# A decoder layer: the root of the second norm applied to the cross scores, the weight sums moved within slot 5, and two projections swapped

## The diff under test

The rows of the second norm are now only centred: the mean is subtracted, and the inverse root is left out. It multiplies the cross scores instead, in the instruction that adds the mask, where a constant 1/16 stood; the constant moves into the copy that writes wa_s. The wait for the root moves with it, from the rows of b to the scores of b. In slot 5 `weight_sums` moves from behind the fourth block of scores to in front of the third, and `weight_totals` moves with it. The root of the third norm for sequences 0 to 3 is now taken behind the last rounding chunk, in front of the loop that adds the last bias. The last projection of the self attention stands in front of the first of the cross attention.

```diff
--- before.py
+++ after.py
@@ -446,6 +446,7 @@
             inverse_root(1, 1)
             ternary(1, (2, 3))
 
+            inverse_root(2, 0)
             for b in range(B):
                 if b == B - 1:
                     for n in POOL_LOW:
@@ -456,8 +457,6 @@
                     pool.wait_ge(x3p_ok, 2 * KD)
                 pool.wait_ge(x2_ok, b + 1)
                 pool.tensor_tensor(x_s[:, b, :], x1_s[:, b, :], b2_s[:], ALU.add).then_inc(xb2_ok, 1)
-                if b == HB - 1:
-                    inverse_root(2, 0)
 
 
         @block.scalar
@@ -519,7 +518,7 @@
 
             def weights_out(m):
                 act.wait_ge(wa_p, m + 1)
-                act.copy(wa_s[:, m, :], banks[WA_BANK[m]][:, 0:D]).then_inc(wa_ok, 1)
+                act.activation(wa_s[:, m, :], banks[WA_BANK[m]][:, 0:D], ACT.Copy, scale=D ** -0.5).then_inc(wa_ok, 1)
 
             act.wait_ge(eps_ok, 1)
             act.activation(gelu_s[:], eps_s[:], ACT.Sqrt).then_inc(set_ok, 1)
@@ -903,6 +902,8 @@
                 if b == B - 2:
                     spread(1, 0)
                 row_max(b, 1)
+                if b == TOTALS:
+                    weight_totals()
                 if b >= 2:
                     divide(b - 2)
                 row_max(b, 2)
@@ -914,23 +915,22 @@
                     weight_sum(1, 0)
                 if b >= 2:
                     heads_low(b - 2)
-                if b == TOTALS:
-                    weight_totals()
                 if b == B - 1:
-                    norm_rows(0)
+                    center_rows(0)
                 shift_low(b)
 
 
-            def norm_rows(b):
+            def center_rows(b):
                 after(dve, xtp_ok, b)
-                wait_root(1, b // HB)
-                normalize(xr_s[:], 1, b, xr_ok)
+                dve.wait_ge(mv_ok, HB * (HALVES + b // HB + 1))
+                dve.tensor_scalar(xr_s[:], x1_s[:, b, :], mv[:, 1, b, 0:1], None, ALU.subtract).then_inc(xr_ok, 1)
 
             def cross_max(b):
 
                 dve.wait_ge(s2_ok, b + 1)
                 after(dve, e2_ok, b)
-                dve.scalar_tensor_tensor(sc_s[:], banks[SC][0:S, 0:S2], D ** -0.5, mask_s,
+                wait_root(1, b // HB)
+                dve.scalar_tensor_tensor(sc_s[:], banks[SC][0:S, 0:S2], root[:, 1, 3, b:b + 1], mask_s,
                                          ALU.mult, ALU.add).then_inc(sc_ok, 1)
                 dve.wait_ge(sc_ok, b + 1)
                 dve.tensor_reduce(red_s[:, 0:1], sc_s[:], AX.X, ALU.max, negate=True).then_inc(nm2_ok, 1)
@@ -983,15 +983,15 @@
             residual(B - 3)
             cross_mask()
             divide(B - 2)
-            norm_rows(1)
+            center_rows(1)
             heads_low(B - 2)
             cross_max(0)
             residual(B - 2)
             cross_reciprocal(0)
-            norm_rows(2)
+            center_rows(2)
             divide(B - 1)
             cross_max(1)
-            norm_rows(3)
+            center_rows(3)
             context_low(0)
             heads_low(B - 1)
             cross_reciprocal(1)
@@ -1002,13 +1002,13 @@
             cross_max(2)
             context_low(1)
             cross_reciprocal(2)
-            norm_rows(4)
+            center_rows(4)
             cross_residual(1)
             for b in (3, 4):
                 cross_max(b)
                 if b == 3:
                     context_low(b - 1)
-                norm_rows(b + 2)
+                center_rows(b + 2)
                 cross_reciprocal(b)
                 if b > 3:
                     context_low(b - 1)
@@ -1017,7 +1017,7 @@
                     spread(2, 0)
 
             cross_max(5)
-            norm_rows(7)
+            center_rows(7)
             cross_reciprocal(5)
             context_low(4)
             cross_residual(4)
@@ -1268,6 +1268,8 @@
                     scores_t(b - 1, 1)
                 if b >= 2:
                     values_to_rows(b - 2)
+                if b == TOTALS:
+                    weight_sums()
                 scores(b, 2)
                 if b >= 1:
                     scores_t(b - 1, 2)
@@ -1283,8 +1285,6 @@
                     pe.wait_ge(r1_ok, 8)
                     value_rows(B - 2)
                     value_rows(B - 1)
-                if b == TOTALS:
-                    weight_sums()
                 if b >= 1:
                     values(b - 1, 1)
                 shift_to_columns(b)
@@ -1434,8 +1434,8 @@
             weighted_context(0)
             heads_to_columns(B - 1)
             queries(2)
+            project(B - 1)
             cross_project(0)
-            project(B - 1)
             for b in range(2, B - 1):
                 x_slot(b)
```

## The computation

```python
def _L0_attn_ref(x, w_qkv, b_qkv, w_out, b_out):      # 16 heads of 16, scale 16 ** -0.5
    q, k, v = jnp.split(x @ w_qkv + b_qkv, 3, axis=-1)   # then split into heads
    scores = jnp.where(mask, jnp.einsum('bhid,bhjd->bhij', q, k) * scale, -jnp.inf)
    out = jnp.einsum('bhij,bhjd->bhid', jax.nn.softmax(scores, axis=-1), v)
    return out.transpose(0, 2, 1, 3).reshape(b, n, d) @ w_out + b_out
...
def _L0_xattn_ref(query, key, value, attn_mask, Wq, Wk, Wv):
    q = jnp.einsum('nsd,ed->nse', query, Wq)
    k = jnp.einsum('ntd,ed->nte', key, Wk)
    v = jnp.einsum('ntd,ed->nte', value, Wv)
    dot = jnp.einsum('nse,nte->nst', q, k) / jnp.sqrt(jnp.asarray(D, q.dtype))
    dot = jnp.where(attn_mask == 0, -jnp.inf, dot)
    return jnp.einsum('nst,nte->nse', jax.nn.softmax(dot, axis=-1), v)
...
def _L0_ffn_ref(x, W1, b1, W2, b2):                   # _ternary: round(w / mean|w|) in -1, 0, 1, used as weights
    h = jnp.einsum('bsd,fd->bsf', x, _ternary(W1)) + b1
    return jnp.einsum('bsf,df->bsd', jax.nn.gelu(h, approximate=False), _ternary(W2)) + b2
...
x = x + _L0_attn_ref(_layernorm(x, axis=-1), L0_attn_w_qkv, L0_attn_b_qkv, L0_attn_w_out, L0_attn_b_out)
x = x + _L0_xattn_ref(_layernorm(x, axis=-1), ctx_1024, ctx_1024, mask_SxS2_ik0, L0_xattn_Wq, L0_xattn_Wk, L0_xattn_Wv)
x = x + _L0_ffn_ref(_layernorm(x, axis=-1), L0_ffn_W1, L0_ffn_b1, L0_ffn_W2, L0_ffn_b2)
```

## The kernel as it stood

| | |
|---|---|
| Median of three runs | 157.4 us (156.71 to 160.13) |
| The profiled execution: its time, and its span | 155.99 us, 154.2 us |
| TensorE matmul, busy | 144.7 us, 94% |
| TensorE weight load, busy | 125.3 us, 81% |
| VectorE, busy | 100.7 us, 65% |
| ScalarE, busy | 80.4 us, 52% |
| GpSimd, busy | 74.3 us, 48% |
| Mean granted TensorE clock | 0.988 of full speed |
| TensorE idle for VectorE's xr_s (L749), in all | 3.4 us, once |
| VectorE idle for GpSimd's root (L395), in all | 4.6 us, once |

### Profiler output for the unedited kernel

How to read it: one execution, slowest core, us unless ns; L and a number is a source line. 1 busy time by engine, 2 the same in 40 slices (tenths; PEclk the granted TensorE clock), 3 DMA queues, 4 the chain that set the end, 5 groups by cost and what they waited for, 6 DMA issues and landing times.

```text
span 154.2 us, 3831 instructions
## 1 busy us (share of the span) xinstructions
PE 144.7 (94%) x1427; PEld 125.3 (81%) x1427; DVE 100.7 (65%) x257; ACT 80.4 (52%) x182; POOL 74.3 (48%) x111
## 2 busy tenths in 40 slices
PE   6999999989998999999999991999999999999893
PEld 2468989888897899898779871988898988999792
DVE  0559995975686895797567623567578378649821
ACT  1587898475553664646364240333446978059300
POOL 3307555897000006879999988998601123010000
PEclk9999999999999999999999999699999999999999
DMA  4999756679997998533332000002111000030011
GB/s 129 352 303 336 260 150 178 180 210 249 216 262 230 282 238 205 208 129 134 126 140 107 0 2 0 0 4 68 51 30 34 26 4 2 4 100 34 0 68 68
DMA packets 11882, 19.73 MB, mean 128 GB/s; under 512 B 1972, under 2 KB 8820, under 8 KB 11608
## 3 DMA queue, kind: packets, MB, share of 16 engines
q1 hardware_dynamic: 11128, 18.53, 41.0%
q10 hardware_dynamic: 704, 0.90, 2.0%
q0 software_dynamic: 32, 0.07, 0.1%
HBM read 12.15 MB, written 0.92 MB: 85 GB/s over the span
## 4 chain that ended last, share of the span: by engine, by line
PE 50%; POOL 22%; SPq 11%; DMA 5%; issue 4%; ACT 3%; DVE 3%; ACTq 0%; POOLq 0%; DVEq 0%
SPq L323 11%; PE bank L1107 9%; PE bank L1375 7%; PE bank L1091 6%; POOL low_s L370 6%; POOL w_s L371 6%; PE bank L1332 6%; DMA k_st<-part_s 5%; POOL w_r L373 5%; PE bank L1142 5%; PE bank L1393 4%; PE bank L1386 3%; PE bank L1183 2%; PE bank L1085 2%; ACT h_s L647 1%
## 5 line engine op out<-in xcount | busy, mean ns | idle before, releaser
L574 ACT ACTIVATE pt_s<-bank 112x448 f32<-112x448 f32 x32 | 16.5, 542 | 12.8 <-PE bank L1210 12.7
L871 DVE TENSOR_REDUCE nmax<-bank 112x4 f32<-112x448 f32 x32 | 18.4, 615 | 1.2 <-PE bank L1199 1.0
L709 DVE BATCH_NORM_STATS2 stats<-x_s 112x6 f32<-112x256 f32 x24 | 9.6, 422 | 6.0 <-DMA x_s<-x 5.5
L1332 PE MATMUL bank<-p2t_s,ctx_r 125*128 125x112 f32 x96 | 13.3, 293 | 0.0
L458 POOL TENSOR_TENSOR x_s<-x_s,b_s 112x256 f32<-112x256 f32 x8 | 5.8, 736 | 14.4 <-DVE x_s L947 9.0
L370 POOL TENSOR_SCALAR low_s<-w_s,thr 128x512 f32<-128x512 f32 x8 | 12.6, 1580 | 0.2 <-POOL thr L438 0.2
L1183 PE MATMUL bank<-k_st,q_st 96*112 96x112 bf16 x128 | 11.9, 215 | 0.9 <-issue 0.4
L1332 PEld LDWEIGHTS bank<-p2t_s,ctx_r 125*128 125x128 f32 x96 | 12.6, 208 | 0.0
L371 POOL TENSOR_SCALAR w_s<-w_s,thr 128x512 f32<-128x512 f32 x8 | 12.6, 1570 | 0.0
L1183 PE MATMUL bank<-q_st,k_st 96*112 96x112 bf16 x128 | 11.9, 215 | 0.0
L1210 PE MATMUL bank<-ms_s,sel_s 128*112 128x112 bf16 x128 | 11.8, 215 | 0.0
(11 more groups left out here) (142 smaller groups left out, 377.0 us busy)
## 6 DMA issues: line engine op xcount, KB each, us to landing
ctx_t<-ctx_cols SPq DMA_DIRECT2D x4, 750.0 KB, 17.9
ctx_r<-ctx_rows SPq DMA_DIRECT2D x4, 750.0 KB
w_s<-w_t SPq DMA_DIRECT2D x2, 1024.0 KB, 10.2
q_st<-part_s SPq DMA_DIRECT2D x12, 112.0 KB, 2.6
k_st<-part_s SPq DMA_DIRECT2D x12, 112.0 KB, 2.3
q_st<-part_s SPq DMA_DIRECT2D x6, 224.0 KB, 4.2
k_st<-part_s SPq DMA_DIRECT2D x6, 224.0 KB, 5.8
x_s<-x SPq DMA_DIRECT2D x2, 448.0 KB, 6.6
```

Of the source, the lines that this page charges most:

```text
L574: act.activation(pt_s[:, g, :, :], banks[2 + g % 2][0:S, 0:GH * S].rearrange("p (h s) -> p h s", h=GH), ACT.Exp, scale=DH ** -0.5).then_in ...
L871: dve.tensor_reduce(nmax[:, b % 2, GH * g:GH * g + GH], banks[score_bank(b, g)][0:S, 0:GH * S].rearrange("p (h s) -> p h s", h=GH), AX.X, ...
L1332: mm = pe.matmul(banks[YY][:, S * m:S * m + S], ctx_r[:, b * CC + c, P * m:P * m + P], p2t_s[:, c, :], start=(c == 0), stop=(c == CC - 1))
```

## Timing with the edit

The edit saved 2.8% of the run time.

The kernel after takes 151.45 us (median of four runs, 151.24 to 151.79), the kernel before 157.64 us (median of four, 156.71 to 160.13). The ratio is 0.9722, with a 95% interval from 0.9671 to 0.9773: faster by 2.8%. The profiled executions took 155.99 us before and 151.44 us after, 4.55 us less.

The account below looks back on a forecast made before the run. TensorE was taken to bound the kernel where the change acts and in the phases behind, so the whole 5.2 us of stall and slow clock comes off: 157.4 less 5.2 is 152.2 us, range 150.6 to 154.4 us.

Parts of the forecast that it names:

- The 5.2 us: Slot between cross scores of sequences 3 and 4: 9.93 us against an undisturbed 4.74, stall and slow clock together.
- this mechanism: At the rows of sequence 4: TensorE idles 3.36 us for GpSimd's root, then the granted clock falls to 0.59.
- slack: Weight sums move from 58.24 us to behind transposes starting at 55.41; GpSimd some 2.3 us sooner, root ends near 92.5.
- Ahead of its use: Third norm's root: moves to about 101.5 to 105.5 us, before it is needed.
- the way to the other side: Start of feed-forward part: saved time lost as TensorE waits for VectorE's third norm or its rows; kernel near 156.5 us.
- The swap only reorders the same work: Last self-attention and first cross-attention projections: exchanging their order leaves the work the same; no cost was counted.
- counted centring like normalizing: VectorE's rows of the second norm: subtracting only the mean costs as much as normalizing.
- counted as free: Copy that writes wa_s: the scale put into it costs nothing.

## Review

### Why the prediction was right on the time, and where its steps missed

The forecast was 152.2 us, 5.2 us less than before, with a range from 150.6 to 154.4 us. Measured were 151.45 us and a ratio of 0.9722, which is 4.4 us of 157.64. The time came out closer than its parts, by some luck. The 5.2 us were read in an execution of 155.99 us but taken off a median of 157.4, which is 1.4 us higher; between the two profiled executions 4.55 us were gained. The gain was put 0.6 us too high and the starting point 1.4 us too high, and the two errors partly cancel.

- **The cause.** The main cause of the gain is that TensorE no longer waits 3.36 us for the rows of sequence 4, which waited for an inverse root that GpSimd ended at 94.78 us, and no longer runs at a reduced clock behind that wait. The prediction had this mechanism. The cross scores of sequences 3 and 4 start 4.72 us apart in place of 9.93, a gain of 5.21 us there, and from sequence 7's scores to the end the two traces take 38.93 and 38.90 us, so what is gained is kept to the end.
- **The price of the clock.** With 16 unused products put into the pause of the kernel before, the rows came no sooner but the clock stayed at full speed, and the way from the scores of sequence 3 to those of 4 took 8.33 us in place of 9.93: 1.6 us of the 5.2 is the clock, 3.6 us is the wait. Of the two levels of TensorE's clock, 1.2 and 2.4 GHz, the stretch behind the stall was mostly at the lower: the mean grant was 0.59, and 12 products took 2.57 us where they otherwise take 1.34. The Trainium skill, in "TensorE: Matmul & The Clock Gate", section "What's actually happening", says that an idle array falls to 1.2 GHz and that activity brings it back to 2.4; the trace agrees, with the 0.59 behind an idle 3.36 us. What the prediction did not know is that this part is not in every run: of 19 runs of the kernel before, four had a mean clock of at least 0.998 and took 154.28 to 154.83 us, twelve had 0.988 or 0.989 and took 155.77 to 156.71 us, and three had 0.978; on a second chip all seven runs had 0.978 or 0.989. The gain of the change is therefore some 3 us in one run and 5 in the next.
- **Which edit earns it.** The prediction gave the whole gain to taking the root off the rows' path and counted the earlier weight sums only as slack. The first half held under a condition that it missed, the second did not hold. With the weight sums moved alone the kernel took 151.94 us (one of four executions 154.95 us, with a lowered clock), beside 156.31 us of the kernel before on the same chip: GpSimd ended the root 2.5 us sooner, the wait shrank to 0.93 us, the clock held in the profiled execution, and 4.10 of the 4.70 us behind the scores of sequence 1 were gained. Centring with the third root moved, but the weight sums left late, took 151.64 us and gained 4.73 us. The two overlap: each is nearly enough, and together, with the projections in their old order, they gain 5.03 us. The condition is the place of the third norm's root.
- **The third root.** "Ahead of its use" held in the kernel after: it ended at 106.07 us, and VectorE came at 108.38 us. The prediction named it in passing and did not see that the gain of centring hangs on it where the weight sums are late. With centring alone, the third root left behind four bias adds, it ended at 110.70 us, TensorE waited 2.23 us for VectorE with a slow clock behind it, and the kernel took 154.35 us. That is close to the way to the other side that the prediction named, a wait of TensorE for VectorE where the feed-forward part begins; TensorE waited there for the low part of the context, which VectorE makes behind the third norm. Either the moved root or the earlier sums keep it off (with the sums early and the root in its old place: 151.70 us, and no wait).
- **The swapped projections.** "The swap only reorders the same work" was wrong. The products of the heads' low part came directly behind the heads' high part, and TensorE waited 0.33 us. With the swap undone the way from the scores of sequence 1 to the end took 69.11 us in place of 69.44. VectorE made that low part 0.23 us later than in the kernel before, its masking there taking 0.60 us in place of 0.54 and its centring 0.79 us where the normalizing took 0.62; how much of the 0.33 us the swap would cost without that was not measured.
- **The sum.** 5.21 us at the stall, less 0.33 for the swap and less about 0.2 over the other slots, is 4.7 us, and 0.1 us was lost ahead of them: 4.6 us of span, 154.2 to 149.6. The 0.2 sits in the six products of the context's projection, which take 0.81 us ahead of the scores of sequences 5 and 6 in place of 0.74 and end with those that need VectorE's low part. VectorE's masking instruction ahead of it is 60 ns longer with a root for each partition than with the constant. That this is the cause is likely but not shown, as it was not tried by itself. The prediction counted centring like normalizing (whose durations scatter widely in both traces) and the longer masking not at all. The scale in the copy, counted as free, made the two copies 397 ns long in place of 386. The masking's row before, then after, with the least, median and greatest duration in ns:

```profile
...
L933 DVE SCALAR_TENSOR_TENSOR sc_s<-bank,mask_i x8: 530/548/549, 76.8 to 116.7; 112x375 f32<-112x375 f32 x8
...
```

```profile
...
L933 DVE SCALAR_TENSOR_TENSOR sc_s<-bank,root,mask_i x8: 598/608/609, 76.8 to 112.2; 112x375 f32<-112x375 f32 x8
...
```

### What to carry to other kernels

When an engine far off the critical path (here GpSimd) ends one small result late, there are two remedies, starting its whole queue earlier or needing the result later; price each alone before counting both. Here the earlier queue alone was worth over 80% of what the two gave together, in the traces, and needing the result later over 90%, but only once the next result in the queue was put right too. When one stall is removed, follow the late engine's queue to its next customer: the consumers now come sooner and the queue doesn't, and here that turned a gain of 5 us into one of 0.9 us in the trace. A pause of the tensor engine costs its length and, in part of the runs, a stretch mostly at the lower clock behind it; what such a pause is worth has to be read from several runs with their clocks.

### What was not expected of the hardware

- The same pause lowers the clock in some executions and not in others: behind 3.36 us of idle, 15 of 19 runs had a mean clock of 0.989 or less; in the kernel with a pause of 2.23 us, 4 of 10 runs had 0.988 or 0.989 and took 155.26 to 155.68 us, the other six had 0.999 or more and took 153.47 to 154.44 us. With a pause of 0.93 us one run of four had 0.987 and took 3 us more than the others, more than the 1.6 us that the lower clock cost in the kernel before; why is open. That these mean clocks fell at this very pause is seen only in the profiled executions.
- Three of the 19 runs of the kernel before had 0.978 and were about 1 us slower still. Where the second dip lies was not looked at.
- VectorE's masking of 112 x 375 scores takes 548 ns with a constant factor and 608 ns with a factor for each partition.
